# The last chunk's second feed-forward product computed with tokens on partitions

## The diff under test

In the last chunk the activations are the stationary operand and w2 the moving one: four products of 128 tokens by 128 features, each in its own bank, come out with tokens on partitions. Their count is 12 matmuls of 128 columns for each k where there were 6 of 256. ScalarE's copy and the four last transposes are gone. The bias arrives as a row in all 128 partitions (`bias_row`, loaded behind x) and VectorE adds it to chunk 15's x in step 13; VectorE adds the product to x block by block.

```diff
-        f_last_down_ps, f_last_yt_ps = (bank[5], bank[0]), (bank[7], bank[6])
+        f_last_ps = (bank[5], bank[0], bank[6], bank[1])
...
-            sp.dma_start(bias[:, :], biases).then_inc(bias_in, 16)
+            sp.dma_start(bias[:, :], biases[:, 0:N_BIAS]).then_inc(bias_in, 16)
...
             load_x(2, RAW_GROUP, x_rest_in)
+            sp.dma_start(bias_row[:, :], biases[:, N_BIAS:N_BIAS + DIM]).then_inc(bias_row_in, 16)
...
                 w, (hi, lo) = w_parts(W_F2 + k * P), parts(c, k)
-                for b in range(2):
-                    last = split_product(pe, f_last_down_ps[b][:, 0:SEQ], w, (hi[:, seq(b)], lo[:, seq(b)]),
+                for n in range(BLOCKS):
+                    if k == 0 and n == 3:
+                        pe.wait_ge(f_gelu_done, c * HCHUNKS + 2)
+                    own = slice(n * P, (n + 1) * P)
+                    last = split_product(pe, f_last_ps[n][:, 0:DIM], (hi[:, own], lo[:, own]), w,
                                          first=k == 0, last=k == HCHUNKS - 1)
                     if k == HCHUNKS - 1:
                         last.then_inc(f_m2, 1)
-
-            def f_last_transpose_y(c, b):
-
-                pe.wait_ge(f_y, c + 1 + b)
-                if b == 0:
-                    pe.wait_ge(f_out, c)
-                for n in range(2):
-                    at = b * SEQ + n * P
-                    last = pe.transpose(f_last_yt_ps[b][:, n * P:(n + 1) * P], y[:, at:at + P], ident[:, :])
-                last.then_inc(f_ty, 1)
...
-            for b in range(2):
-                f_last_transpose_y(GROUPS - 1, b)
...
-            def f_last_y_out(c, b):
-
-                act.wait_ge(f_m2, c + 1 + b)
-                identity(y[:, seq(b)], f_last_down_ps[b][:, 0:SEQ], B_F2).then_inc(f_y, 1)
...
             def f_last_residual(c, b):
 
-                dve.wait_ge(f_ty, c + 1 + b)
-                x_half = x_all[:, c * GROUP + b * SEQ:c * GROUP + (b + 1) * SEQ]
-                dve.tensor_tensor(x_half, f_last_yt_ps[b][:, 0:SEQ], x_half, ALU.add).then_inc(f_out, 1)
+                for n in (2 * b, 2 * b + 1):
+                    dve.wait_ge(f_m2, c + 1 + n)
+                    last = dve.tensor_tensor(x_block(c, n), f_last_ps[n][:, 0:DIM], x_block(c, n), ALU.add)
+                last.then_inc(f_out, 1)
+
+            def f_last_bias(c):
+
+                dve.wait_ge(bias_row_in, 16)
+                for n in range(BLOCKS):
+                    last = dve.tensor_tensor(x_block(c, n), x_block(c, n), bias_row[:, :], ALU.add)
+                last.then_inc(f_biased, 1)
...
+                if left == 2:
+                    f_last_bias(GROUPS - 1)
                 if left:
                     f_g_out(c + 1, 2)
```

More of the change, by code:

```diff
@@ L94, in preln_block @@
         bias = sb("bias", [P, N_BIAS])
+        bias_row = sb("bias_row", [P, DIM])
         half_b1 = sb("half_b1", [P, 1])
@@ L164, in preln_block @@
             sem, ("w_first_in", "wqk_in", "wv_in", "wv_half_in", "wof_in"))
+        bias_row_in, f_biased = sem("bias_row_in"), sem("f_biased")
         zeros_ready, consts_ready, bias_ready = sem("zeros_ready"), sem("consts_ready"), sem("bias_ready")
@@ L1103, in _ @@
             f_steps(act, step)
-            for b in range(2):
-                f_last_y_out(GROUPS - 1, b)
         @block.vector
@@ L1420, in _ @@
             f_steps(dve, step)
+            dve.wait_ge(f_biased, 1)
+            dve.sem_inc(dve_passed, 1)
             for b in range(2):
@@ L1447 @@
         "biases": _np.concatenate([columns(a[k]) for k in (
-            "L0_attn_bg", "L0_attn_b1", "L0_attn_b2", "L0_attn_bo", "L0_ffn_b1", "L0_ffn_b2")], axis=1),
+            "L0_attn_bg", "L0_attn_b1", "L0_attn_b2", "L0_attn_bo", "L0_ffn_b1", "L0_ffn_b2")] + [_np.tile(a["L0_ffn_b2"], (P, 1))], axis=1),
     }
```

## The computation

```python
x = x + attention(layernorm(x), ...)
h = gelu(layernorm(x) @ w1 + b1)      # exact gelu, 128 -> 512
x = x + h @ w2 + b2                   # 512 -> 128
return x
```

## Where the time went without the edit

| | |
|---|---|
| median of 3 runs | 1141.55 us (1141.1 to 1141.56) |
| the profiled execution's own time | 1141.13 us |
| its span in the trace | 1139.3 us |
| granted TensorE clock | 1.0 of full speed |
| TensorE busy | 1131.8 us (99%) |
| ScalarE busy | 1016.0 us (89%) |
| VectorE busy | 900.9 us (79%) |
| TensorE's share of the chain that ended last | 95% |
| stores of the output: 15 of 256.0 KB, 2 of 128.0 KB | 2.3 us and 1.9 us from issue to landing |

### Its profile

How to read it: one execution, slowest core, us unless ns; L and a number is a source line. 1 busy time by engine, 2 the same in 40 slices (tenths; PEclk the granted TensorE clock), 3 DMA queues, 4 the chain that set the end, 5 groups by cost and what they waited for, 6 DMA issues and landing times.

```text
span 1139.3 us, 32975 instructions
## 1 busy us (share of the span) xinstructions
PE 1131.8 (99%) x9553; PEld 933.6 (82%) x9553; DVE 900.9 (79%) x3533; ACT 1016.0 (89%) x3076; POOL 856.4 (75%) x1695
## 2 busy tenths in 40 slices
PE   8999999999999999999999999999999999999998
PEld 7788888888888888888888888888888888887887
DVE  8878777788777778777787777777777787887996
ACT  7989898888989898888889888988899898989997
POOL 6997878778787878787887878788787878784220
PEclk9999999999999999999999999999999999999999
DMA  6200000000000000000000000000000000000112
GB/s 190 57 3 1 2 0 0 0 0 0 0 0 0 0 0 0 0 0 0 0 0 0 0 0 0 0 0 0 0 0 0 0 0 0 1 2 7 41 37 65
DMA packets 13122, 11.58 MB, mean 10 GB/s; under 512 B 672, under 2 KB 10400, under 8 KB 13088
## 3 DMA queue, kind: packets, MB, share of 16 engines
q1 hardware_dynamic: 13088, 11.16, 3.3%
HBM read 6.96 MB, written 4.19 MB: 10 GB/s over the span
## 4 chain that ended last, share of the span: by engine, by line
PE 95%; DVE 2%; ACT 2%; POOL 0%; issue 0%; DVEq 0%; POOLq 0%
PE bank L685 18%; PE bank L652 17%; PE bank L215 15%; PE bank L666 14%; PE bank L216 13%; PE bank L217 13%; PE bank L662 1%; ACT work L906 1%; DVE work L1143 1%; PE bank L582 1%; PE bank L693 1%; PE bank L617 1%; PE bank L717 1%; PE bank L801 0%; DVE k_lo L1114 0%
## 5 line engine op out<-in xcount | busy, mean ns | idle before, releaser
L906 ACT ACTIVATE work<-work,row_min 128x192 f32<-128x192 f32 (+1 forms) x1024 | 485.2, 479 | 103.6 <-DVE row_min L1143 102.8
L412 POOL TENSOR_SCALAR work<-work,inv_sum 128x256 f32<-128x256 f32 (+2 forms) x1024 | 435.9, 439 | 134.1 <-DVE inv_sum L1152 132.3
L1143 DVE CUSTOM_DVE_ANT_0 work<-bank,mask 128x192 f32<-128x192 f32 (+1 forms) x512 | 169.5, 387 | 78.3 <-PE bank L652 75.2
L685 PE MATMUL bank<-work,v 128*64 128x256 f32 (+1 forms) x2048 | 222.0, 359 | 0.0
L666 PE MATMUL bank<-ident,work 128*128 128x128 f32 x1536 | 202.5, 272 | 0.0
L906 ACT ACTIVATION_READ_ACCUMULATOR work<-work,row_min 128x1 f32 x1024 | 197.3, 193 | 0.0
L666 PEld LDWEIGHTS bank<-ident,work 128*128 128x128 f32 x1536 | 178.8, 140 | 15.1
L685 PEld LDWEIGHTS bank<-work,v 128*64 128x64 f32 x2048 | 135.7, 136 | 59.8 <-issue 0.7
L422 POOL TENSOR_TENSOR o_lo<-o_f,o_hi 128x512 fp32r<-128x512 f32 x128 | 165.7, 1295 | 10.7
L1143 DVE CUSTOM_DVE_ANT_0 work<-bank,mask_turned 128x192 f32<-128x192 f32 (+1 forms) x512 | 168.6, 385 | 0.0
L652 PE MATMUL bank<-k_hi,q_hi 64*128 64x192 f32 (+1 forms) x1024 | 156.6, 301 | 1.5 <-DVE q_lo L1114 0.7
(11 more groups left out here) (152 smaller groups left out, 2496.1 us busy)
## 6 DMA issues: line engine op xcount, KB each, us to landing
out<-x_all SPq DMA_DIRECT2D x15, 256.0 KB, 2.3
x_all<-in_wgt SPq DMA_DIRECT2D x2, 448.0 KB, 5.2
x_all<-in_wgt SPq DMA_DIRECT2D x2, 256.0 KB, 5.0
late_raw<-in_wot SPq DMA_DIRECT2D x1, 512.0 KB, 6.2
late_raw<-in_fw SPq DMA_DIRECT2D x2, 256.0 KB, 7.1
x_all<-in_x SPq DMA_DIRECT2D x2, 128.0 KB, 2.2
x_all<-in_x SPq DMA_DIRECT2D x1, 256.0 KB, 6.9
out<-x_all SPq DMA_DIRECT2D x2, 128.0 KB, 1.9
```

The lines of the kernel that those rows point to most:

```text
L412: last = pool.tensor_scalar(a, a, scale, 1.0, ALU.mult, ALU.mult)
L685: last = pe.matmul(dst, v[:, 2 * b + j, head:head + HEAD_DIM], src, start=j == 0, stop=j == 1)
L906: last = act.activation(a, a, ACT.Exp, bias=row_min[:, s % 4, n:n + 1], scale=-1.0, accum_out=row_sum[:, s % 4, n:n + 1])
L1143: last = dve.tensor_tensor_reduce(out=probs[:, s % 4, PROBS_OFF[hd][i]:PROBS_OFF[hd][i] + KEYS[i]], in0=s_ps[s % 2][hd][:, M_OFF[i]:M_OFF[ ...
```

## Timing with the edit

The kernel needs nearly the same time, 0.15% more.

| | before | after |
|---|---|---|
| median of 20 runs | 1141.31 us (1141.03 to 1141.61) | 1142.86 us (1142.73 to 1143.32) |
| profiled span | 1139.3 us | 1141.0 us |
| granted TensorE clock | 1.0 | 1.0 |
| TensorE busy, matmuls | 1131.8 us, x9553 | 1133.2 us, x9573 |
| last two stores, issue to landing | 1.9 us | 2.2 us |

The change costs 1.55 us: the ratio is 1.0015, with a 95% interval of 1.0009 to 1.0021. The interval lies above 1, so the loss is real, and it is small, 0.14%.

A forecast was written before the change was run, and what follows sets the result against it. TensorE was taken to bound the last step: 2.4 us more for its products less about 1.0 us gained behind the last one gave +1.4 us, so 1142.9 us, with a range of 1141.4 to 1144.2 us.

The forecast's parts named there:

- The last step is bound by TensorE, with no gap: Last of 16 feed-forward steps: 24 products and chunk 14's four transposes carry TensorE from 1131.98 to about 1135.43 us.
- 48 x 0.11 us against 24 x 0.12 us, +2.4 us: Last step's products on TensorE: 5.3 us instead of 2.9 us, so the last product ends near 1137.85 us.
- The doubt that came with it: Strongest rival, last step's products: one load needs half of 0.11 us, 48 products cost 2.9 us, end about 1141.0 us.
- About 1.0 us gained behind the last product: Kernel's end: the residual starts at the product's end instead of waiting for ScalarE and TensorE, worth about 1.0 us.
- The stores follow the last residual as before, in 2.4 us: Kernel's end: last residual ends near 1138.25 us instead of 1136.90, and the stores follow 1.35 us later than before.
- The bias's four additions are free: VectorE, step 13: some 1 us falls into 0.71 us idle before the third low part, needed some 4 us later.

## Review

### Why the prediction was right

The forecast was +1.4 us, 1142.9 us, most likely within 0.2% of before; the kernel took 1142.86 us against 1141.31, +1.55 us. The main cause is the one it named: in the last step TensorE does 48 products of 128 columns instead of 24 of 256, each with a weight load of its own, and a weight load of 128 columns sets a floor of 0.11 us, so half the columns go at nearly the old pitch (0.12 us). The last product's end moved out by 2.43 us. With it moved chunk 14's transposes and store, which stand ahead of the last quarter of the products: the store was issued 1.85 us later, counted from the step's start, and the span ended 1.80 us later. With the old product (w2 stationary, 256 tokens moving) under the new ending (the residual straight from PSUM, without copy and transposes) the kernel took 1141.24 us, where the kernel before took 1141.19 us, so the product brings all of the loss. With only 64 stationary columns, and as many products, the pitch fell to 0.06 us and the time to 1141.22 us; with only 64 moving columns it stayed at 0.11 us while the granted clock was 1.0.

Point by point:

- *The last step is bound by TensorE, with no gap.* Right: the products follow each other without a gap in both kernels. The products' 2.43 us came out as 1.27 us at the last residual, counted from the step's start, since 1.16 us left the path behind them.
- *48 x 0.11 us against 24 x 0.12 us, +2.4 us.* Right, +2.43 us measured. The pitch was read off the products of the attention scores, whose rounds of 192 columns took 0.11 us, hardly less than those of 256. The doubt that came with it, that the two heads' loads in a round run one after the other and a single one takes half as long, did not come true: a single load of 128 columns takes 0.11 us too. That the two heads' loads run side by side follows only if a load of 64 rows takes as long as one of 128; the trace gives both the same modelled duration, 0.19 us, but no run takes them apart. The kernel with 64 stationary columns shows what the other case would have given, 1141.22 us, where the prediction put about 1141.0 us; its own gain of 1.0 us would have made that 1140.5 us.
- *About 1.0 us gained behind the last product.* A little small for the kernel as changed: the residual ended 0.32 us behind the product instead of 1.48 us, a gain of 1.16 us. But 0.48 us of it is only there because the product is late: behind the old product the same ending left 0.80 us, since VectorE was still adding chunk 14's residual. And there the 0.68 us gained at the residual was worth nothing in time, 1141.24 us against 1141.19.
- *The stores follow the last residual as before, in 2.4 us.* This step failed. They took 2.93 us. The prediction moved only chunk 15's residual and left out what the longer product does to chunk 14's store. Chunk 14's transposes stand ahead of the last of the product's four parts, and three slower parts now stand ahead of them; its residual went from 1134.75 to 1136.49 us, and its 256 KB store came to be issued 0.59 us ahead of chunk 15's first instead of 0.92 us. SyncE issues them one after another, 0.38 to 0.48 us each, and the 512 KB of the three go out without a pause in about 2 us, so the last ones land in 2.2 instead of 1.9 us. The end of the span stood 3.6 to 3.7 us behind the issue of chunk 14's store in both kernels, and again with the old product under the new ending. With chunk 14's transposes two parts earlier the kernel took 1142.07 us, 0.88 us over the kernel before, and its last residual was followed by the end in 2.3 us.
- *The bias's four additions are free.* Right, with little to spare in the idle time itself: they took 0.89 us against its 0.71 us, overlapping their neighbours at both ends, and VectorE's next work, the low part of the gelu's third chunk, started at 1125.60 us, against 1125.69 before, with this execution 0.1 us ahead. Its slack was put at some 4 us and is 2.4 us: it ends at 1126.28, and TensorE's matmul of it starts at 1128.64.

The sum came out 0.15 us low against the medians and 0.3 us low against the two traces (1.7 us). In these the missed 0.53 us of the stores was partly made up by the 0.16 us more gained behind the product and by an execution that reached the last step 0.1 us earlier. That the misses nearly cancel is luck: the forecast followed chunk 15's residual, which came 1.27 us later, while the end, as the traces read, followed chunk 14's store, which came 1.85 us later. A good sum doesn't show that each term was good.

The Trainium skill, "TensorE: Matmul & The Clock Gate", section "LDWEIGHTS (loading the stationary operand)", puts a weight load at its columns divided by 1.2, in ns, whatever the number of rows; the estimate by it is 107 ns for 128 columns and 53 ns for 64. The pitches measured here agree, 0.11 us and 0.06 us, though the second could also be the streaming. Its section "Back-to-back issue gap" has 81 ns per matmul for a sustained stream of load and matmul at 128 columns, by which the 48 products would be estimated at 3.9 us; these float32r products measured 0.11 us each, and the measurement decides.

### What to carry to other kernels

A product that uses each stationary block once pays one weight load for it; here that was 0.11 us for 128 columns, with 128 columns moving or with 64. So before swapping the roles of two operands to save a transpose, count the loads, and look in the trace for a narrower product with the same load to see where its pitch stops falling. What such a swap removes at the end of a kernel must also be priced in the kernel's own queues: here, under the old product, chunk 14's residual on VectorE and the three stores one behind another took all of it. Ask of every store near the end what a longer product ahead of it does to its issue. The last work of the chunk before belongs well ahead of the last chunk's, so that its store is out of the way; that alone was worth some 0.6 us here.

### What the hardware showed that was not expected

The clock can fall in the last microseconds of a run. With products of 64 moving columns over loads of 128, TensorE was at full clock from 1132.0 to 1136.4 us and at a mean of 0.54 from 1136.4 to 1139.1 us; the pitch went from 0.11 to 0.21 us and the modelled weight load from 0.19 to 0.33 us, though the engine had work without a gap. The same number of products with 128 columns stayed at 1.0. The two kernels differ in the moving columns alone; one trace shows the fall, and what exactly brought it on was not tested. So work left out of a product doesn't always make it shorter: with half the streaming the kernel took 1143.56 us, 0.7 us more than with all of it.
